# First two outputs of each head moved behind the last score bank of row 6

**Trace summary.** One profiled execution on the slowest core, in us unless ns is written; L12 is line 12 of the kernel. 1 busy time (PEld: TensorE's weight loads), 2 busy tenths in 40 slices (PEclk: granted clock), 3 DMA queues, 4 the chain that ended last, 5 costly groups with the idle time before them and its releaser, 6 DMA issues.

```text
span 1249.3 us, 18375 instructions
## 1 busy us (share of the span) xinstructions
PE 1228.2 (98%) x6320; PEld 1000.6 (80%) x6320; DVE 1012.8 (81%) x2246; ACT 973.9 (78%) x1505; POOL 1062.9 (85%) x664
## 2 busy tenths in 40 slices
PE   8899999999999999999999999999999999999998
PEld 6677878788787878787887878787887878787998
DVE  6888878888887978787888878888888879787453
ACT  6887878787888878787878878787878888784664
POOL 5599998999989898998899899989899888683664
PEclk9999999999999999999999999999999999999999
DMA  4473636364564636373654636363655545464001
GB/s 118 108 155 78 136 60 142 82 128 98 112 124 87 123 72 134 66 153 72 129 106 96 130 71 135 63 139 82 121 104 107 119 81 112 115 148 138 9 26 35
DMA packets 69829, 128.45 MB, mean 103 GB/s; under 512 B 34732, under 2 KB 55084, under 8 KB 57064
## 3 DMA queue, kind: packets, MB, share of 16 engines
q0 software_dynamic: 14800, 103.82, 40.8%
q1 hardware_dynamic: 54936, 23.46, 7.3%
HBM read 21.23 MB, written 6.41 MB: 22 GB/s over the span
## 4 chain that ended last, share of the span: by engine, by line
PE 93%; DVE 3%; ACT 1%; issue 1%; DMA 1%; POOL 0%; SPq 0%; POOLq 0%; DVEq 0%; ACTq 0%
PE ps_s L641 60%; PE ps_x L641 29%; PE ps_s L745 3%; DVE qmax L1295 1%; ACT probs L1055 1%; DMA acc<-in_x 1%; DVE stats L1198 1%; PE ps_x L745 0%; POOL rstd L436 0%; DVE acc L1530 0%; ACT probs L978 0%; PE ps_s L885 0%; ACT pool_sum L1064 0%; DVE mv L1203 0%; DVE acc L1330 0%
## 5 line engine op out<-in xcount | busy, mean ns | idle before, releaser
L1295 DVE TENSOR_REDUCE qmax<-ps_s 128x1 f32<-128x512 f32 x1024 | 684.8, 686 | 149.4 <-PE ps_s L641 148.5
L1055 ACT ACTIVATE probs<-ps_s,negmax 128x1024 f32<-128x1024 f32 x512 | 566.8, 1114 | 208.3 <-DVE negmax L1299 208.1
L525 POOL TENSOR_TENSOR pool_sum<-probs,pool_sum 128x2048 f32<-128x2048 f32 x95 | 462.6, 4870 | 15.0 <-ACT probs L1064 15.0
L641 PE MATMUL ps_s<-k_hi,q_hi 128*128 128x512 f32 x1024 | 407.8, 398 | 7.1 <-ACT probs L1055 7.0
L641 PE MATMUL ps_s<-k_hi,q_lo 128*128 128x512 f32 x1024 | 399.6, 390 | 0.0
L641 PE MATMUL ps_s<-k_lo,q_hi 128*128 128x512 f32 x1024 | 399.3, 390 | 0.0
L641 PEld LDWEIGHTS ps_s<-k_hi,q_hi 128*128 128x128 f32 x1024 | 192.2, 188 | 75.3 <-ACT probs L1055 30.9
L641 PEld LDWEIGHTS ps_s<-k_hi,q_lo 128*128 128x128 f32 x1024 | 192.2, 188 | 41.9
L641 PEld LDWEIGHTS ps_s<-k_lo,q_hi 128*128 128x128 f32 x1024 | 192.5, 188 | 35.6
L511 POOL TENSOR_SCALAR probs<-probs,rinv 128x2048 f32<-128x2048 f32 x95 | 201.6, 2122 | 19.6 <-DVE rinv L1310 18.1
L1064 ACT ACTIVATE probs<-probs,rinv 128x2048 f32<-128x2048 f32 x95 | 190.9, 2009 | 0.0
(11 more groups left out here) (195 smaller groups left out, 1943.1 us busy)
## 6 DMA issues: line engine op xcount, KB each, us to landing
dma_sum<-probs POOLq DMA_DIRECT2D x95, 1024.0 KB, 7.0
w_quantised<-quantised POOLq DMA_DIRECT2D x12, 296.0 KB, 3.0
wk_raw<-in_w_qk SPq DMA_DIRECT2D x16, 128.0 KB, 2.8
wq_raw<-in_w_qk SPq DMA_DIRECT2D x16, 128.0 KB, 2.5
wv_raw<-in_w_v SPq DMA_DIRECT2D x16, 128.0 KB, 7.7
wo_raw<-in_w_o SPq DMA_DIRECT2D x16, 128.0 KB, 7.4
ffn_raw<-in_w SPq DMA_DIRECT2D x8, 256.0 KB, 3.5
out<-acc SPq DMA_DIRECT2D x7, 256.0 KB, 2.1
```

Source lines behind the costliest of these rows:

```text
L525: pool.tensor_tensor(pool_sum[:, :], probs[:, buffer(h, u), :], pool_sum[:, :], ALU.add).then_inc(pool_added, 1)
L641: ins = pe.matmul(ps, a, b, start=first and i == 0, stop=last and i == n - 1)
L1055: act.activation(probs[:, buffer(h, r), j * PAIR:(j + 1) * PAIR], score_pair(h, r, j), ACT.Exp, bias=negmax[:, r % 2:r % 2 + 1], scale=1.0 ...
L1295: dve.tensor_reduce(qmax[:, r % 2, bank:bank + 1], score_bank(h, r, bank), AX_X, ALU.max).then_inc(qmax_done, 1)
```

**Old kernel.**

| | before |
|---|---|
| measured time, median of 3 runs | 1251.04 us |
| the profiled execution's own time | 1251.15 us |
| its span | 1249.3 us |
| TensorE matmul (PE) busy | 1228.2 us, 98% |
| TensorE weight load (PEld) busy | 1000.6 us, 80% |
| VectorE (DVE) busy | 1012.8 us, 81% |
| ScalarE (ACT) busy | 973.9 us, 78% |
| GpSimd (POOL) busy | 1062.9 us, 85% |
| mean granted TensorE clock | 0.999 |
| share of PE in the chain that ended last | 93% |

**Computes.**

```python
def attn(x, w_qkv, w_o):                     # x: (1, 2048, 256), 16 heads of 128
    qkv = einsum('bsh,hf->bsf', x, w_qkv)    # split into q, k, v per head
    scores = einsum('bhqd,bhkd->bhqk', q, k) / sqrt(128)
    probs = softmax(scores, axis=-1)
    values = einsum('bhqk,bhkd->bhkd', probs, v)   # column sums of probs, times v
    return einsum('bsf,fh->bsh', values, w_o)      # values of all heads side by side

def ffn(x, w1, b1, w2, b2):                  # w1, w2 ternary, b1 and b2 added
    return gelu(x @ w1q.T + b1) @ w2q.T + b2

x = x + layernorm(attn(layernorm(x), w_qkv, w_o))
x = x + layernorm(ffn(layernorm(x), w1, b1, w2, b2))
```

**Modification.** The two outputs are issued on TensorE behind bank 3 of row 6 in place of bank 1, in heads 1 to 15. On VectorE the addition of output 0 moves from between banks 1 and 2 of row 6 to between banks 0 and 1 of row 7; the addition of output 1 stays behind bank 1 of row 7. The order of products in `ps_x` is the same, and so is every wait.

```diff
@@ others() @@
                 if r == 5 and bank == 0:
                     queries(h, 2)
-                if r == 6 and bank == 1 and inner:
+                if r == 6 and bank == 3 and inner:
                     output(h - 1, 0)
                     output(h - 1, 1)
                 if r == 7 and bank == 1 and inner:
@@ head() on VectorE @@
                 maxima(6, (0, 1))
-                add_rows(h - 1, 0) if inner else product_lo("q", h, 2)
+                if not inner:
+                    product_lo("q", h, 2)
                 maxima(6, (2, 3))
                 row_max(h, 6)
                 row_totals(h, 4)
                 magnitudes(h, 6)
-                maxima(7, (0, 1))
+                maxima(7, (0,))
+                if inner:
+                    add_rows(h - 1, 0)
+                maxima(7, (1,))
                 row_inverses(h, 4)
                 if inner:
                     add_rows(h - 1, 1)
```

**After the run.** Slower: a run takes 2.8% more time than it did.

The changed kernel takes 1286.05 us (median of 5 runs, 1285.74 to 1286.38) against 1251.15 us before (median of 5): 34.9 us slower, ratio 1.0281, 95% interval 1.027 to 1.0292. The granted TensorE clock is 1.0 in the profiled run and was 0.999 before, so the clock has no part in it.

A forecast was written before the change was run, and what follows sets the result against it. TensorE, busy 98% of the span, was taken to bound the kernel; 2.4 us a head of waits less 0.2 to 0.3 us back leaves 2.2 us, 33 us over 15 heads, so 1284 us (1269 to 1293).

The forecast's parts named there:

- both waits: TensorE idles about 1.4 us before bank 2 of row 6, and about 1.0 us before the values product of row 7.
- the second wait: Values product behind bank 1 of row 7 waits for VectorE's addition of output 0, about 1.0 us a head.
- the upper end of the range: 1293 us, described as both TensorE waits in full with nothing back.
- the outputs filled time which could not be used otherwise: Row 6, between banks 1 and 2: outputs (1.43 us) cover waiting for row 5's exponentials; moved, TensorE idles about 1.4 us.
- the addition's new place costs about as much again: Row 7: output 0's addition, now behind the maximum of bank 0, delays the values product about 1.0 us more.
- 1.7 us less the 0.7 us of bank 1: Row 7: 0.64 us, 0.87 us and about 0.2 us of signals, against TensorE's 0.7 us for bank 1.
- The 0.2 us for signals: Row 7, after bank 0 is done: estimated signal time of about 0.2 us on the way to the values product.
- 0.2 to 0.3 us a head comes back at a later wait: Later short TensorE waits for ScalarE were to give back 0.2 to 0.3 us of the 2.4 us a head.
- 2.2 us for the balance of a head: What is left of 2.4 us a head after 0.2 to 0.3 us comes back; 15 heads give 33 us.
- the way to 1248 us: Row 5's exponentials come earlier without row 6's addition, so bank 2 finds its place free; faster by over 0.2%: chance 0.03.
- the time that score banks lose behind the outputs: Row 6: 0.2 us lost behind the outputs would go too, 15 times, on the way to 1248 us.

**Why the prediction was right.**

I predicted 1284 us (1269 to 1293), slower with a chance of 0.94; measured were 1286.05 us. The direction, the size and both waits are borne out. Two of its terms are a little off, two inputs of the second wait are off and cancel, and the upper end of the range is not what its words say.

- **Main cause.** The change costs 34.9 us because TensorE, which is the engine that sets the time, now stands idle twice in each of the 15 heads that have outputs inside the loop. It has no more work to do than before. First, score bank 2 of row 6 shares its place in PSUM with the first half of row 5's scores and has to wait until ScalarE has taken their exponentials. The two outputs (1.43 us of matmuls) used to fill just that time. With them behind bank 3, TensorE is ready 1.52 us too early (544.77 for a start at 546.29). Bank 2 comes no sooner than before, 1.75 us after the last matmul of bank 1 in both kernels, and the outputs' 1.44 us are added behind it. Second, the values product of row 7 takes the PSUM bank of output 0 and has to wait for VectorE's addition of it, which now stands behind a maximum that itself waits for the next score bank: 1.03 us (550.61 for a start at 551.64).
- **That the outputs filled time which could not be used otherwise: right.** When the same 12 matmuls a head were made a second time in their old place, TensorE was busy 20 us longer (1230.9 to 1250.8 us), and the kernel took 1286.68 us, 0.6 us more than the changed kernel. The wait hangs on ScalarE: with nothing changed but the place of its 2.02 us scaling, now behind the exponentials of row 5, the time came down to 1279.61 us.
- **That the addition's new place costs about as much again: right.** With the outputs late and the addition early the kernel took 1268.7 us; with the outputs in their old place and the addition late, 1267.76 us; with neither, 1250.86 us on that chip. The halves, 17.8 and 16.9 us, give 34.7 us, and the whole is 34.9 us.
- **That this second wait is 1.7 us less the 0.7 us of bank 1: right by two errors that cancel.** The 0.2 us for signals in the 1.7 us was an estimate from no row, and the traces show 0.09 us in its place: bank 0 of row 7 is done at 550.08, its maximum starts at 550.11, the additions end at 551.58 and the values product starts at 551.64. That is 1.56 us in all. Of bank 1's time 0.53 us are left to cover it, and not 0.7 us, as TensorE has begun bank 1 before bank 0 is done. The difference is 1.03 us.
- **That 0.2 to 0.3 us a head comes back at a later wait: right in kind, too large in the balance.** Before the change TensorE waited for ScalarE once more, in row 8, where four score banks took 3.00 us; after it they take 2.72 us. That is 0.28 us back, but the new wait for the addition is followed by a slower start, a term that the prediction does not have: the second matmul of the values product comes 0.34 us after the first and not 0.23 us. From there to the next outputs 8.44 us became 8.29 us, so 0.15 us is what was got back on balance. Behind bank 2 there was a short wait and such a start already before.
- **The sum.** I took 2.4 us for the two waits, and 2.2 us for the balance of a head; the traces give 2.50 less 0.15, or 2.35 us. Of the 0.15 us a head that are missing, 0.10 us are in the first part (1.44 us of outputs, 1.03 us of waiting and 0.03 us of slightly later starts in row 7), and 0.05 us in what comes back. Times 15 that is about the 2 us by which the prediction is low.
- **The range.** The upper end, 1293 us, was said to be both waits in full with nothing back. That is 1.43 and 1.0 us, 15 times, or 36.5 us, and gives 1287.5 us; no term stands behind the rest. The measured time lies below this too.
- **That VectorE and ScalarE would be quicker in rows 5 and 6 once no addition stands between the maxima of row 6 (the way to 1248 us): did not come.** The exponentials that TensorE waits for belong to row 5. Before the change they ended at 532.58, and the addition that was taken out of VectorE's way began at 532.64, so it had not held them up. In the changed kernel VectorE takes the last two banks of row 6 with 1.01 us of idle time in front of them: it had room there, but no data. Nor did the time that score banks lose behind the outputs come back: banks 2 and 3 of row 6 take 1.49 us in both kernels, and two banks elsewhere take 1.36 us.

```profile
547.29 1.39 DVE L1295 TENSOR_REDUCE qmax<-ps_s 128x1 f32<-128x512 f32 x2 [1.01 <-PE ps_s L641]
```

The Trainium skill says in "Perfetto Trace Analysis", section "Optimization Strategy", that one and the same gap, repeated on the engine that should be busy, can mean that there is too little SBUF or PSUM for the next tile. The trace agrees: bank 2 does wait for its place in PSUM, with 1.36 us of idle time in head after head. But its place came free no sooner before the change, with the same three pairs of banks; the outputs filled the time, and the new order of the work laid the gap open. Whether a fourth pair of banks would close it no run shows.

**What to carry to other kernels.**

On an engine that is 98% busy, a product that doesn't depend on its neighbours may stand exactly where that engine would otherwise wait; before it is moved, look at what the instruction behind it waits for, and when that ends (here exponentials that ended 0.15 us before the matmul began). When an addition that frees a PSUM bank is moved behind a step that waits for new data, the product that takes over the bank pays for as much of that step as TensorE has no other work to cover (1.03 us a head here): the reader's place in its queue is to be fixed by the next writer's start, and not only by when the data comes. And a cheap test of whether an engine idles at some place is to give it the same work twice there and see whether the time moves.

**What was not expected of the hardware.**

A wait of TensorE costs more than its length: behind both waits the first matmul lasts 0.50 us in the trace and not 0.39, and the next one starts 0.34 us after it and not 0.23 us (546.29 and 546.63, 551.64 and 551.98). A short delay is enough: before the change bank 2 started at 532.73, some 0.1 us later than it could have behind the outputs, and its second matmul came at 533.07, 0.34 us after it. The 0.11 us behind the values product, once a head, are 1.7 us of the run. When the addition of output 0 was moved ahead of row 7's maxima in the changed kernel, the time fell by 2.3 us more than I had expected, and these 1.7 us are most of it. And matmul busy time went up (1228.2 to 1230.9 us) in a kernel in which TensorE waited more, so it does not show such a loss by itself; the waits, the chain and the distances between starts do.
